# Where ScalarE's exponential stands in a unit of self attention: ahead of the copy and of the split, or behind them

## Chip, core and metric

The kernel runs on one core of one Trainium2 chip. The metric is the device time of one execution in microseconds, from the first to the last instruction of the core. A core has TensorE (PE, matrix products into the eight banks of PSUM), VectorE (DVE), ScalarE (ACT), GpSimd (POOL) and SyncE (SP, which here issues the large transfers). Each engine runs its own list of instructions in order; semaphores tie them together. An instruction that waits holds up all that stand behind it on its engine.

## What is computed

A decoder layer on 4 x 512 tokens of width 128: self attention with relative positions (16 heads of 8), cross attention to 77 tokens, a mixture of 8 experts, with a layer norm after each. The change is in self attention, which is:

```python
q = (xn @ Wq + bq).reshape(b, s, H, HD)
k = (xn @ Wk + bk).reshape(b, s, H, HD)
val = (xn @ Wv + bv).reshape(b, s, H, HD)
p = (pe @ Wpos).reshape(s, H, HD)
AC = jnp.einsum('bihd,bjhd->bhij', q + u, k)
BD = jnp.einsum('bihd,jhd->bhij', q + v, p)
BD = _relative_shift(BD)
attn = jax.nn.softmax((AC + BD) / math.sqrt(d), axis=-1)
out = jnp.einsum('bhij,bjhd->bihd', attn, val).reshape(b, s, d)
out = out @ Wf + bf
```

`_relative_shift` moves each row of BD by its own amount. The kernel does it by writing BD to DRAM with one pitch and reading it back with another.

## The kernel before

The kernel is written engine by engine, with semaphores by hand. Self attention is a loop over units. An iteration (`it`, 16 in all) is one sequence of the batch and a group of four heads; it has 16 units (`k` = 0 to 15), four blocks of 128 queries for each of the four heads. There are N = 256 units, and the step number s = 16 it + k runs on all engines alike. A unit's stages are spread over steps:

- `positions(n)` on TensorE (L610): two matmuls for one block of queries and two heads, the product BD, into the two PSUM banks psD. It is issued at even steps, for the pair n = 14 + s/2; the first 14 pairs (EARLY) are done ahead of the loop. There are 128 pairs, so the last one is issued at s = 226.
- `row_pair(n)` on ScalarE (L370), "the copy": it takes psD to `staged` in SBUF, from which SyncE writes to DRAM (L244, L246) and reads back shifted into `bd` (L268). psD is a single buffer: `positions` waits for `s_row` of the copy before. A copy that begins to refill a `staged` buffer waits for the write of that buffer to have landed (`w_land`).
- `content(n)` on TensorE (L624): the product AC, each step.
- `negate(n)` on VectorE (L471): minus the scaled sum of AC and BD, and its smallest value. `shift(n)` takes that value away, on VectorE for even units (L477), on GpSimd for odd ones (L305).
- `turn(n)` on TensorE (L632), at step n + 3: four transposes into one of two banks psT.
- `exp(n)` on ScalarE (L377), at step n + 3: the exponential of psT to `probT`. `turn(n)` waits for `exp(n - 2)`.
- `weigh` on TensorE (L648), at steps of k = 1, 5, 9, 13: 32 small matmuls of the probabilities with the values; `out_T` and `norm` on VectorE, `turn_out` on TensorE (L655) at k = 7 and 15.
- `project` on TensorE (L592) at k = 0 and 6: queries and keys of later iterations, to the bank psG. ScalarE's `high` (L361), "the split", takes the high part of such a projection at k = 1, 3 and 7; VectorE's `stack` (L450) adds the rest at k = 2, 4 and 8. `high` at k = 3 waits for the stack of k = 2. `positions` at k = 4 waits for the stack `qvs` that an earlier iteration made at its k = 2 (`stack_no(it - 2, FOR_BD)`; the pairs run 14 ahead, so it is the one just made).

On TensorE a pair of steps is: positions, content, turn, (project); content, turn, (weigh or turn_out). On ScalarE a step is, before: the copy (at even s), the split (at k = 1, 3, 7), the exponential.

Of the kernel before, what the change touches and what calls it, by code (L numbers as in the profile page):

```python
# [30 lines left out]
LAG = 3  # L31
# [58 lines left out]
def self_attention(nc, t, ident, epsc, attn, psum, xr, c, c_loaded):  # L90
    with ExitStack() as ctx:
# [113 lines left out]
        def stack_no(it, kind):  # L205

            return 5 + 3 * it + {FOR_BD: 0, FOR_Q: 1, FOR_K: 2}[kind] - 2 * (it == ITS - 2)

        def projection_no(it, kind):

            return 3 + 2 * it + (kind == FOR_K) - (it == ITS - 2)

        def pair_place(n):

            it, k = n // (UNITS // 2), n % (UNITS // 2)
            return it, k // QB, k % QB
# [15 lines left out]
        with nc.Block() as block:  # L232
# [118 lines left out]
            @block.scalar  # L351
            def _(act):
                def high(m, made, kind, g, bank=psG):

                    col = 1 if kind == FOR_K else 0
                    act.wait_ge(s_proj, made + 1)
                    if kind == FOR_Q:
                        act.wait_ge(s_stk, m)
                    elif m >= 2:
                        act.wait_ge(s_stk, m - 1)  # L360
                    act.activation(hi[:, m % 2, :], bank, ACT.Identity, bias=biasm[:, g, kind:kind + 1],  # L361
                                   scale=lom[:, col:col + 1]).then_inc(s_high, 1)

                def row_pair(n):
                    it, hp, r = pair_place(n)
                    act.wait_ge(s_d, n + 1)
                    if r == 0 and it:
                        act.wait_ge(w_land[2 * hp], 32 * it)
                        act.wait_ge(w_land[2 * hp + 1], 32 * it)
                    act.activation(staged[:, 2 * hp:2 * hp + 2, r, 1:ROW], psD, ACT.Copy).then_inc(s_row, 1)  # L370

                def exp(n):
                    blk = n // 4
                    act.wait_ge(s_tr, n + 1)
                    if n % QB == 0 and blk >= 2:
                        act.wait_ge(s_pv, blk - 1)
                    act.activation(probT[:, blk % 2, n % 4, :, :], psT[n % 2].rearrange("p (j i) -> p j i", j=QB),  # L377
                                   ACT.Exp, scale=-1.0).then_inc(s_exp, 1)

                def first_high(m):  # L380
                    made, kind, it, bank = FIRST_STACKS[m]
                    high(m, made, kind, it % HG, bank)

                def pos_high(g):
                    act.wait_ge(pp, g + 1)
                    act.activation(posh[:, g, :], psA[POS_BANK[g]], ACT.Identity, scale=lom[:, 1:2]).then_inc(ph, 1)

                def rows_T(q):
                    act.wait_ge(tp, q + 1)
                    act.activation(xnT[:, q * S:(q + 1) * S].rearrange("e (p t) -> e t p", t=QB),  # L390
                                   psA[X_BANK[q]].rearrange("e (t p) -> e t p", t=QB), ACT.Identity,
                                   bias=gb[:, 1:2], scale=gb[:, 0:1]).then_inc(xe, 1)

                def root(n, tiles):
                    act.wait_ge(stat, tiles.stop)
                    act.activation(rstd[:, tiles], mv[:, tiles, 1], ACT.Sqrt, bias=epsc[:, 0:1]).then_inc(sq, 1)

                for dst, src, done in ((lom[:], t["lom"], pos_in), (gb[:], t["gb"], id_in), (peT, t["peT"], pos_in),
                                       (wposc, t["wposC"], pos_in)):
                    act.dma_start(dst, src).then_inc(done, 16)  # L400
                for q in (1, 3):
                    act.dma_start(x[:, 4 * q:4 * q + 4, :],
                                  t["x"][q].rearrange("(p t) d -> p t d", t=QB)).then_inc(x_in[q], 16)
                act.wait_ge(epsm, 1)
                act.activation(rstd[:, 0:1], epsc[:], ACT.Sqrt).then_inc(warm, 1)
                act.wait_ge(warm, 1)
                root(1, slice(0, QB))
                act.wait_ge(id_in, 32)
                rows_T(0)
                act.wait_ge(pos_in, 16 * 3)  # L410
                pos_high(0)
                act.wait_ge(bs, 5)
                first_high(0)
                root(2, slice(QB, NT))
                row_pair(0)
                row_pair(2)
                first_high(1)
                row_pair(4)
                first_high(2)
                row_pair(6)  # L420
                first_high(3)
                first_high(4)
                pos_high(1)
                pos_high(2)
                row_pair(8)
                pos_high(3)
                row_pair(10)
                for q in range(1, B):
                    rows_T(q)
                row_pair(12)  # L430
                for s in range(N + LAG):
                    it, k = s // UNITS, s % UNITS
                    if k % 2 == 0 and EARLY + s // 2 < N // 2:
                        row_pair(EARLY + s // 2)
                    if it + 2 < ITS and k in (1, 3):
                        kind = FOR_BD if k == 1 else FOR_Q
                        high(stack_no(it, kind), projection_no(it, FOR_Q), kind, (it + 2) % HG)
                    if it + 1 < ITS and k == 7:
                        high(stack_no(it, FOR_K), projection_no(it, FOR_K), FOR_K, (it + 1) % HG)
                    if s >= LAG:  # L440
                        exp(s - LAG)

            @block.vector
            def _(v):
# [1335 lines left out]
```

## Time and profile before

| | us |
|---|---|
| three runs | 723.66, 730.73, 731.84 (median 730.73) |
| profiled execution | 725.53, its span 723.8 |
| stretch of the loop's position pairs | about 40 to 364 |

```profile
PE 665.4 (92%) x5628; PEld 494.1 (68%) x5628; DVE 551.8 (76%) x1351; ACT 563.5 (78%) x875; POOL 345.8 (48%) x344
PE   4889999999999999999998788999689999999993
ACT  3668778788887888878865578998478999999993
PEclk9989999999999999999999999999869999999997
DMA  3799999999999999999992200000004122122101
L370 ACT ACTIVATE staged<-psum 128x1024 f32<-128x1024 f32 x121 | 124.3, 1027 | 54.6 <-PE psum L610 48.4
L377 ACT ACTIVATE probT<-psum 128x512 f32<-128x512 f32 x256 | 149.8, 597 | 17.2 <-PE psum L632 15.2
L610 PE MATMUL psum<-pos,qvs 32*128 32x512 f32 x256 | 64.6, 509 | 17.3 <-issue 10.6
```

The first line gives busy time, share of the span and number of instructions of each engine (PEld is TensorE's loading of weights, beside its matmuls). The next four cut the span into 40 slices of 18 us, with the busy share in tenths; PEclk is the granted clock of TensorE, DMA the share of the 16 transfer engines. The last three are groups of instructions: line, engine, what they write and read, count; busy us in all and mean ns of one; the idle time of the engine ahead of them and what ended most of it. "issue" stands where the profile shows nothing that was waited for.

### The profile page before, as it was taken

The numbers are of one execution on the slowest core, as the hardware profiler recorded it, in microseconds if no ns is written. First come the engines' busy times: TensorE is split into PE (matmuls) and PEld (weight loads), VectorE is DVE, ScalarE is ACT, GpSimd is POOL, SyncE is SP. The second block draws the span as 40 slices with busy tenths as digits, with TensorE's granted clock in tenths as the row PEclk, the third lists the DMA queues.
The fourth block names the chain that finished last, engine by engine and source line by source line (L and its number), as shares of the span: only waits on it lengthen the run. The fifth ranks groups of instructions, "written<-read, shape, count | busy, mean of one in ns | idle before, by whom it ended". The sixth has DMA issues, their size and how long they took to land. (4 is left out here: it accounts for less than half of the span.)

```text
span 723.8 us, 16269 instructions
## 1 busy us (share of the span) xinstructions
PE 665.4 (92%) x5628; PEld 494.1 (68%) x5628; DVE 551.8 (76%) x1351; ACT 563.5 (78%) x875; POOL 345.8 (48%) x344
## 2 busy tenths in 40 slices
PE   4889999999999999999998788999689999999993
PEld 1356666676666766667677546888668888888882
DVE  5667777778777787777887498886765887787877
ACT  3668778788887888878865578998478999999993
POOL 4537766777667776777778413225000332133300
PEclk9989999999999999999999999999869999999997
DMA  3799999999999999999992200000004122122101
GB/s 127 297 376 356 392 389 401 400 386 403 393 394 383 380 393 384 381 393 372 394 376 106 60 1 1 1 0 1 1 1 149 65 83 87 30 87 87 58 0 59
DMA packets 34433, 156.48 MB, mean 216 GB/s; under 512 B 5995, under 2 KB 12447, under 8 KB 16959
## 3 DMA queue, kind: packets, MB, share of 16 engines
q1 hardware_dynamic: 33503, 154.56, 56.2%
q10 hardware_dynamic: 864, 1.05, 0.5%
q8 instruction: 40, 0.66, 0.4%
q14 instruction: 26, 0.21, 0.1%
HBM read 83.04 MB, written 72.56 MB: 215 GB/s over the span
## 5 line engine op out<-in xcount | busy, mean ns | idle before, releaser
L305 POOL TENSOR_SCALAR neg<-neg,nmax 128x512 f32<-128x512 f32 x128 | 214.2, 1674 | 98.0 <-DVE nmax L471 95.0
L471 DVE CUSTOM_DVE_ANT_0 neg<-psum,bd 128x512 f32<-128x512 f32 x256 | 175.4, 689 | 78.3 <-PE psum L624 76.3
L370 ACT ACTIVATE staged<-psum 128x1024 f32<-128x1024 f32 x121 | 124.3, 1027 | 54.6 <-PE psum L610 48.4
L377 ACT ACTIVATE probT<-psum 128x512 f32<-128x512 f32 x256 | 149.8, 597 | 17.2 <-PE psum L632 15.2
L632 PE MATMUL psum<-ident,neg 128*128 128x128 f32 x1024 | 155.3, 274 | 2.5 <-POOL neg L305 2.1
L632 PEld LDWEIGHTS psum<-ident,neg 128*128 128x128 f32 x1024 | 126.6, 141 | 30.6 <-issue 8.0
L624 PE MATMUL psum<-ksz,qus 128*128 128x512 f32 x256 | 135.5, 529 | 0.0
L1525 DVE TENSOR_TENSOR hl<-hf,hh 128x512 fp32r<-128x512 f32 x128 | 93.8, 738 | 37.9 <-ACT hh L1474 35.3
L1470 ACT ACTIVATE hf<-psum,b 128x512 f32<-128x512 f32 x128 | 88.2, 689 | 12.5 <-PE psum L1621 5.5
L1474 ACT ACTIVATE hh<-psum,b 128x512 fp32r<-128x512 f32 x128 | 87.3, 682 | 0.0
L610 PE MATMUL psum<-pos,qvs 32*128 32x512 f32 x256 | 64.6, 509 | 17.3 <-issue 10.6
L624 PEld LDWEIGHTS psum<-ksz,qus 128*128 128x128 f32 x256 | 48.6, 190 | 37.2 <-issue 33.9
L648 PE MATMUL psum<-probT,vz 128*32 128x128 f32 x2048 | 69.2, 276 | 0.7 <-ACT probT L377 0.7
L477 DVE TENSOR_SCALAR neg<-neg,nmax 128x512 f32<-128x512 f32 x128 | 65.5, 512 | 0.0
L1369 POOL COPY b2e<-b 128x1 f32 (+1 forms) x8 | 3.9, 482 | 117.5 <-DVE part L1548 70.2
L648 PEld LDWEIGHTS psum<-probT,vz 128*32 128x32 f32 x2048 | 52.0, 109 | 11.5 <-issue 10.4
L610 PEld LDWEIGHTS psum<-pos,qvs 32*128 32x128 f32 x256 | 24.6, 189 | 47.2 <-issue 35.2
L361 ACT ACTIVATE hi<-psum,biasm,lom 128x512 fp32r<-128x512 f32 x48 | 37.3, 777 | 19.8 <-DVE qvs L450 12.2
L1621 PE MATMUL psum<-x2Th,w1h 128*128 128x512 f32 x126 | 50.3, 399 | 2.0 <-ACT hh L1474 1.6
L1640 PE MATMUL psum<-hh,w2h 128*128 128x512 f32 x128 | 50.8, 397 | 0.0
L1640 PE MATMUL psum<-hl,w2h 128*128 128x512 f32 x128 | 50.1, 392 | 0.0
L1640 PE MATMUL psum<-hh,w2l 128*128 128x512 f32 x128 | 50.1, 391 | 0.0
(169 smaller groups left out, 1080.5 us busy)
## 6 DMA issues: line engine op xcount, KB each, us to landing
bd_rows<-staged SPq DMA_DIRECT2D x64, 1026.0 KB, 6.8
bd<-bd_rows SPq DMA_DIRECT2D x64, 1024.0 KB, 10.0
share<-gate_rows SPq DMA_DIRECT2D x8, 1024.0 KB, 4.7
bd_rows<-staged SPq DMA_DIRECT2D x64, 64.1 KB, 7.6
w<-in_w SPq DMA_DIRECT2D x16, 256.0 KB, 3.0
out<-final SPq DMA_DIRECT2D x4, 256.0 KB, 2.2
wst<-in_wst SPq DMA_DIRECT2D x1, 520.0 KB, 6.8
xr<-in_x SPq DMA_DIRECT2D x2, 256.0 KB, 5.4
```

The source lines that it names most:

```text
L305: pool.tensor_scalar(neg[:, n % NEGS, :], neg[:, n % NEGS, :], nmax[:, n % NEGS:n % NEGS + 1], None, ALU.subtract).then_inc(s_sub, 1)
L370: act.activation(staged[:, 2 * hp:2 * hp + 2, r, 1:ROW], psD, ACT.Copy).then_inc(s_row, 1)
L377: act.activation(probT[:, blk % 2, n % 4, :, :], psT[n % 2].rearrange("p (j i) -> p j i", j=QB), ACT.Exp, scale=-1.0).then_inc(s_exp, 1)
L471: v.tensor_tensor_reduce(neg[:, n % NEGS, :], psA[n % 2], bd[:, h % RING, n % QB, :], -SCALE, HUGE, ALU.add, ALU.min, nmax[:, n % NEGS:n % ...
L610: last = pe.matmul(bank[:, a, :], qvs[band, it % 2, r * P:(r + 1) * P], pos[band, it % HG, :], start=True, stop=True)
L624: pe.matmul(psA[n % 2], qus[:, it % 3, r * P:(r + 1) * P], ksz[:, it % 2, h, :], start=True, stop=True).then_inc(s_ac, 1)
L632: last = pe.transpose(psT[n % 2][:, j * P:(j + 1) * P], neg[:, n % NEGS, j * P:(j + 1) * P], ident[:])
L648: last = pe.matmul(psO[BAND * r:BAND * r + BAND, 0:P], vz[:, it % 2, j, h, :], probT[:, blk % 2, r, j, :], start=j == 0 and h % 2 == 0, st ...
L1470: act.activation(hf[:, c, :], psum[:, c, :], ACT.Gelu_apprx_tanh, bias=w.b1[:, par, c:c + 1]).then_inc(s["gelu"], 1)
L1474: act.activation(hh[:, k % 2, c, :], psum[:, c, :], ACT.Gelu_apprx_tanh, bias=w.b1[:, par, c:c + 1]).then_inc(s["gelu_high"], 1)
L1525: v.tensor_tensor(hl[:, k % 2, c, :], hf[:, c, :], hh[:, k % 2, c, :].bitcast(F32), ALU.subtract).then_inc(s["gelu_low"], 1)
L1640: last = pe.matmul(psum[:, bankY + k % YS, :], parts[0][a][:, par, c, :], parts[1][x][:, k % 2, c, :], start=c == 0 and (a, x) == PASSES[0 ...
```

## The change

In ScalarE's loop the call of `exp(s - LAG)` goes from the end of a step to its start. Nothing else in the kernel is touched.

```diff
                 row_pair(12)
                 for s in range(N + LAG):
                     it, k = s // UNITS, s % UNITS
+                    if s >= LAG:
+                        exp(s - LAG)
                     if k % 2 == 0 and EARLY + s // 2 < N // 2:
                         row_pair(EARLY + s // 2)
                     if it + 2 < ITS and k in (1, 3):
@@ -437,8 +439,6 @@
                         high(stack_no(it, kind), projection_no(it, FOR_Q), kind, (it + 2) % HG)
                     if it + 1 < ITS and k == 7:
                         high(stack_no(it, FOR_K), projection_no(it, FOR_K), FOR_K, (it + 1) % HG)
-                    if s >= LAG:
-                        exp(s - LAG)
```

ScalarE's order at the start of the loop and through its steps k = 0 to 6, as it stood, is this (`hi` is a split, `staged` a copy, `probT` an exponential; x2 are two in a row):

```order
26 L370 ACTIVATE staged<-psum 128x2x512
27 L361 ACTIVATE hi<-psum,biasm,lom 128x512
28 L377 ACT_TABLE_LOAD
29 L377 ACTIVATE probT<-psum 128x512
30 L370 ACTIVATE staged<-psum 128x2x512
31 L377 ACTIVATE probT<-psum 128x512 x2
32 L370 ACTIVATE staged<-psum 128x2x512
33 L377 ACTIVATE probT<-psum 128x512
34 L361 ACTIVATE hi<-psum,biasm,lom 128x512
35 L377 ACTIVATE probT<-psum 128x512
```

Row 27 is the split of step 3, rows 28 and 29 the exponential of that step, 30 the copy of step 4, 31 the exponentials of steps 4 and 5. The same place of ScalarE's list in the changed kernel:

```order
26 L370 ACTIVATE staged<-psum 128x2x512
27 L377 ACT_TABLE_LOAD
28 L377 ACTIVATE probT<-psum 128x512
29 L361 ACTIVATE hi<-psum,biasm,lom 128x512
30 L377 ACTIVATE probT<-psum 128x512
31 L370 ACTIVATE staged<-psum 128x2x512
32 L377 ACTIVATE probT<-psum 128x512 x2
33 L370 ACTIVATE staged<-psum 128x2x512
34 L377 ACTIVATE probT<-psum 128x512
35 L361 ACTIVATE hi<-psum,biasm,lom 128x512
```

The table load and the first exponential (rows 27 and 28) now stand ahead of the split, and the exponential of step 4 (row 30) ahead of that step's copy (row 31). From there on the pattern of kinds reads alike, but each exponential is of one place later: of the two between two copies, the first now belongs to the odd step and the second to the even step after it. TensorE, VectorE, GpSimd and SyncE have the same lists as before.

## Rows read from the trace of the kernel before

**Rows 1.** Windows, one iteration: each engine's busy us, clock, DMA share, GB/s.

```profile
core 0: us, PE busy (x) PEld busy (x) DVE busy (x) ACT busy (x) POOL busy (x), PEclk, DMA share, GB/s
202.26:224.89 22.63, 21.89 (x231) 15.56 (x230) 17.71 (x50) 18.45 (x28) 16.31 (x15) 1.00 1.00 392
```

**Rows 2.** Timeline of TensorE, position pairs of one iteration: start, duration, [idle before].

```profile
202.26 0.50 PE L610 MATMUL psum<-pos,qvs 32*128 32x512 f32 x2
...
206.09 0.50 PE L610 MATMUL psum<-pos,qvs 32*128 32x512 f32 x2
...
208.87 0.49 PE L610 MATMUL psum<-pos,qvs 32*128 32x512 f32 x2 [0.74 <-issue]
...
211.85 0.50 PE L610 MATMUL psum<-pos,qvs 32*128 32x512 f32 x2
...
214.78 0.50 PE L610 MATMUL psum<-pos,qvs 32*128 32x512 f32 x2
...
217.77 0.50 PE L610 MATMUL psum<-pos,qvs 32*128 32x512 f32 x2
...
219.74 0.49 PE L610 MATMUL psum<-pos,qvs 32*128 32x512 f32 x2
...
222.71 0.50 PE L610 MATMUL psum<-pos,qvs 32*128 32x512 f32 x2
...
224.89 0.50 PE L610 MATMUL psum<-pos,qvs 32*128 32x512 f32 x2
```

**Rows 3.** Waits: who waited for whom, us in all, times, longest.

```profile
ACT staged L370 <- PE psum L610: 48.4, 58, 3.5
...
ACT probT L377 <- PE psum L632: 15.2, 17, 1.5
...
PE psum L610 <- ACT staged L370: 3.2, 4, 1.0
```

**Rows 4.** Timeline of TensorE, first iteration, positions of k = 10 and 12.

```profile
57.43 0.50 PE L610 MATMUL psum<-pos,qvs 32*128 32x512 f32 x2
...
59.40 0.50 PE L610 MATMUL psum<-pos,qvs 32*128 32x512 f32 x2
```

**Rows 5.** Timeline of ScalarE, the copy of k = 10 there.

```profile
57.97 1.03 ACT L370 ACTIVATE staged<-psum 128x1024 f32<-128x1024 f32 x1 [0.85 <-PE psum L610]
```

**Rows 6.** Timeline of TensorE, first and second iteration, stalls and transposes.

```profile
46.27 0.57 PE L610 MATMUL psum<-pos,qvs 32*128 32x512 f32 x2 [1.01 <-issue]
...
50.11 0.79 PE L610 MATMUL psum<-pos,qvs 32*128 32x512 f32 x2
...
66.85 0.60 PE L632 MATMUL psum<-ident,neg 128*128 128x128 f32 x4
...
75.27 0.50 PE L610 MATMUL psum<-pos,qvs 32*128 32x512 f32 x2 [1.05 <-ACT staged L370]
...
76.03 0.60 PE L632 MATMUL psum<-ident,neg 128*128 128x128 f32 x4
...
86.81 0.50 PE L610 MATMUL psum<-pos,qvs 32*128 32x512 f32 x2 [0.62 <-ACT staged L370]
```

**Rows 7.** Timeline of ScalarE, second iteration: exponentials and copies back to back.

```profile
67.50 0.59 ACT L377 ACTIVATE probT<-psum 128x512 f32<-128x512 f32 x1
...
74.19 1.03 ACT L370 ACTIVATE staged<-psum 128x1024 f32<-128x1024 f32 x1 [1.76 <-DMA bd_rows<-staged]
75.11 1.08 ACT L377 ACTIVATE probT<-psum 128x512 f32<-128x512 f32 x2
76.06 1.05 ACT L370 ACTIVATE staged<-psum 128x1024 f32<-128x1024 f32 x1
```

**Rows 8.** Timeline of ScalarE, first iteration: a split and the table load.

```profile
46.27 0.78 ACT L361 ACTIVATE hi<-psum,biasm,lom 128x512 fp32r<-128x512 f32 x1 [1.35 <-DVE qvs L450]
47.06 1.28 ACT L377 ACT_TABLE_LOAD   x1
```

**Rows 9.** Windows, a stretch of the first iteration (columns as in rows 1).

```profile
46.00:50.00 4.00, 3.47 (x12) 2.31 (x12) 3.50 (x10) 3.70 (x5) 1.77 (x2) 0.57 1.01 365
```

## The prediction

> **What bounds the kernel now.** I first read the busy shares of the page: TensorE is busy nearly all the time, but the page calls that no proof of a peak, so I looked at one turn of the loop. Over the 22.63 us of a whole iteration (16 units) TensorE is busy 21.89, ScalarE 18.45, VectorE 17.71, at a granted clock of 1.00 [rows 1]. The starts of the position pairs on TensorE then show what each pair of units (steps s even, s+1) takes: 3.83, 2.78, 2.98, 2.93, 2.99, 1.97, 2.97 and 2.18 us for k = 0, 2, ... 14 [rows 2]. They repeat to 0.02 us in all later iterations. The reader is to see that only one start in eight has idle time ahead of it (0.74 us, k = 4): otherwise TensorE goes from one instruction to the next. The waits say the same from the other side: ScalarE waits 48.4 us for TensorE's positions, while TensorE waits for ScalarE's copies 3.2 us in all [rows 3]. The pairs differ by what else is in them: the 32 matmuls of `weigh` (1.01 us from their start to the next position pair) stand in those of k = 0, 4, 8, 12; a projection in k = 0 and 6; the pairs k = 10 and 14 have least, and are short.
>
> ScalarE has slack, but of one kind only. `positions` for the next pair writes the same two banks psD that the copy L370 empties, so it must wait for that copy. Now the copy begins as soon as the positions are done: in the pair k = 10 of the first iteration the positions start at 57.43, the copy at 57.97 (0.54 later) and ends at 59.00, beside content and transposes; TensorE reaches the next positions at 59.40 [rows 4, 5]. So 0.40 us are to spare even in the shortest pair.
>
> **The change.** No instruction is added or taken away on TensorE, VectorE, GpSimd or SyncE, no DMA either; ScalarE issues its instructions in another order. In steady pairs one thing moves: at an even step the order copy, exponential becomes exponential, copy. The exponential of unit s-3 waits for turn(s-3), which stands on TensorE behind positions and content of the same step. What is queued behind the waiting exponential is the copy, and who waits for the copy is the next `positions`, in order ahead of everything else on TensorE. So a closed ring comes into being, of which the present trace has every link:
>
> - position pair to the transposes behind it: 75.27 to 76.03, 0.76 us [rows 6];
> - start of the four transposes (66.85) to the start of an exponential that they released (67.50): 0.65 [rows 6, 7];
> - exponential to what follows at once on ScalarE: two exponentials at 75.11, the copy at 76.06, so 0.95 for two and 0.48 for one [rows 7]. One standing alone lasts 0.59 (67.50), so they overlap by 0.11;
> - start of a copy (74.19) to the position pair that waited for it (75.27): 1.08 [rows 6, 7].
>
> The ring is 0.76 + 0.65 + 0.48 + 1.08 = 2.97 us. It is a floor for a pair of units. A pair with more work than that on TensorE hides the delay wholly; one with less is stretched to 2.97. By the list of pairs [rows 2]: k = 0, 4, 8, 12 (3.83, 2.98, 2.99, 2.97) cost nothing, their cover being `weigh`; without it they too would go from about 2 to 2.97, a loss of 1 each. k = 6 (2.93) costs 0.04, its cover is the projection and the transposed output. k = 2 goes from 2.78 to 2.97, 0.19: its stall for the stack qvs lies inside the new one and isn't added. k = 10 goes from 1.97 to 2.97, **1.00**, and k = 14 from 2.18 to 2.97, **0.79**. An iteration becomes 22.63 + 2.02 = 24.65 us.
>
> How often: there are 128 position pairs, the first 14 ahead of the loop, so 114 in it, up to s = 226. Periods that end at such a pair: 14 of k = 10 and 14 of k = 14; of k = 2 and 6, 13 each that are regular (the first iteration is a start-up of its own). 14 x (1.00 + 0.79) + 13 x (0.19 + 0.04) = 28.1 us. After the last position pair ScalarE's order is the old one.
>
> Taken off: in the second iteration two copies wait for the write of their buffer to land, and TensorE then stands 1.05 and 0.62 us (75.27, 86.81) [rows 6]. The slower loop reaches these copies later (by 1.00 + 0.79 + 0.19 = 2.0 us at the first, and 0.9 more since the copy itself is later), so I let both vanish: -1.7. A term I leave at nothing: the table load. It stands between the copying part and the first exponential, 1.28 us long, after a split that had waited 1.35 for VectorE [rows 8]; now it comes ahead of that split and may use the wait. Bounds: 0 to -1.3.
>
> The splitting at k = 1, 3, 7 now comes behind the unit's exponential. For k = 1 the stack made from it is taken by VectorE only in step k = 2, behind the content there, and since pair k = 0 lasts 3.83 the split is over by then even if an exponential (0.59) and its wait stand ahead. That stack holds the position pair of k = 4 until 2.78 after that of k = 2, which stays under 2.97. In a pair of k = 2 ScalarE has exponential, copy, exponential, split; copy 1.08 ahead of the next position pair, 0.92 to the exponential (74.19 to 75.11), 0.48 to the split, which so starts 0.32 behind that pair's start and lasts 0.78 [rows 7, 8]. It is over at 1.10, and the next exponential is wanted at 0.76 + 0.65 = 1.41. Nothing is late. The writes to DRAM start some 0.9 us later after their positions; VectorE's waits name no landing of bd, and the slower loop adds 2 us an iteration, so I cost that at nothing.
>
> **Row against rule.** The ring holds the step from one ScalarE instruction to the next at 0.48 us [rows 7]. The Trainium skill (ScalarE: Activation LUTs, What ACT_TABLE_LOAD costs) gives an activation with immediate scale 186 ns plus 0.833 ns per element and an overlap of about 93 ns, which is 0.52 us for 512 elements. By that the ring would be 3.01, as an estimate from this page: 0.04 more on seven pairs of 14 iterations, some 4 us more in all. The row is of this kernel and I keep it.
>
> **Sum.** The profiled execution took 725.5 us (span 723.8). 725.5 + 28.1 - 1.7 = 751.9. The median of the three runs, 730.7, lies 5.2 above that execution, their lowest (723.7) 1.8 below it. I forecast **754**, between 752 and the 757 that the median would give.
>
> **Rivals.**
> - *Not slower: transfers pace the loop.* The DMA share of the iteration is 1.00 at 392 GB/s [rows 1]. If the rows' way through DRAM set the 22.63 us, TensorE's new stalls would fall into time that is waited for anyway, and the kernel would stay at 725 to 731. It decides where the transfers of an iteration need over 24.65 us. For it speaks that share; against it that TensorE has no gap for VectorE's input from bd, the periods are TensorE's own work to 0.02 us [rows 2], and the list of waits has no line of VectorE for such a landing. 5 in 100, in which I also count a gain from psT coming free earlier (in the loop TensorE hardly ever waits for an exponential; the exponentials wait 15.2 us for transposes [rows 3]).
> - *The change does less than it says.* ScalarE's ring could be shorter than its links added up, since each comes from another place, or startup gains more. With 2.80 instead of 2.97, k = 2 and 6 cost nothing, k = 10 and 14 0.83 and 0.62: 20 us, and with the median's offset left out and the table load hidden 725.5 + 20 - 1.7 - 1.3 = 742. 5 in 100 for under 743.
> - *The clock falls.* In the first iteration TensorE stood 1.01 us ahead of a position pair, after a pair with one set of transposes, and the granted clock of 46 to 50 was 0.57, thus mostly the level of 1.2 GHz; the pair without `weigh` lasted 3.84 (46.27 to 50.11) [rows 6, 9]. The new stall of k = 10 is as long. Against it: the pair k = 2 of each iteration has the same work as k = 10 and a stall of 0.74 behind it, and the iteration stays at 1.00 [rows 1, 2]; and after the 1.05 ahead of 75.27 the transposes still follow in 0.76, as at the full clock [rows 6]. A fall in each iteration over two such pairs would cost 2 x (3.84 - 2.97) = 1.7 us, 24 us in 14: 778 with the forecast; in a few iterations it stays within the range. 10 in 100 for over 772. The Trainium skill (TensorE: Matmul & The Clock Gate, A second HAM failure mode: psum-queue depth-cycling) tells of this: short idles between groups of matmuls, from cycling through PSUM, that make the clock swing. By that rule this rival would be the likeliest, as nearly the whole loop gets such idles; the trace agrees only for the first iteration.
> - *The forecast:* 80 in 100, 743 to 772.
>
> **The numbers.** The bounds of the ring, 2.80 and 3.05 (0.08 more on seven pairs of 14 iterations, 8 us), give 742 and 760; the offset of the median adds 5, falls of the clock in a few iterations the rest: **743 to 772**. A measurement of this kernel can tell about 1% from no change. Slower by over 1%: the forecast, the clock, and nearly all of the shorter ring, 0.95. Within 1%: 0.04. Faster: 0.01.
>
> **What would show it.** In the profile after: position pairs at 2.97 us or just over in k = 2, 6, 10, 14, and 3.83 for k = 0; an iteration of 24.6 to 24.9; about 40 us of TensorE's idle time ahead of L610 in place of the present, put to the copy L370 (0.2 to 1.0 each); the exponential's wait for L632 up from 15.2 to over 60 and the copy's own wait for L610 near nothing; clock 1.00 in the loop; cross attention and experts as before. It would be wrong if the pair k = 10 stayed under 2.5 us (the ring isn't there), or if content matmuls there take 0.79 instead of 0.50 (the clock).

## The result, and the profile after

| | before | after |
|---|---|---|
| median | 730.4 us (4 runs, 723.7 to 731.8) | 755.1 us (4 runs, 754.0 to 756.5) |
| ratio | 1 | 1.036, 95% interval 1.033 to 1.039 |
| span of the profiled execution | 723.8 us | 752.6 us |

The kernel is 3.6% slower; 754 (743 to 772) was forecast. The page after, in its first parts and the three groups of the loop:

```profile
PE 667.4 (89%) x5628; PEld 496.3 (66%) x5628; DVE 550.3 (73%) x1351; ACT 561.0 (75%) x875; POOL 346.4 (46%) x344
...
PE   4888989898888989898988887999789999999993
...
PEclk9599999999999999999999989999969999999997
DMA  3899999899989999998997020000003211222101
...
L377 ACT ACTIVATE probT<-psum 128x512 f32<-128x512 f32 x256 | 153.4, 600 | 107.1 <-PE psum L632 105.7
...
L370 ACT ACTIVATE staged<-psum 128x1024 f32<-128x1024 f32 x121 | 123.6, 1021 | 10.2 <-PE psum L610 10.2
...
L610 PE MATMUL psum<-pos,qvs 32*128 32x512 f32 x256 | 63.9, 503 | 43.4 <-ACT staged L370 38.9
```

Nothing does more work: the busy times of all engines are those of before within 2.5 us. What changed is who waits. The exponential waits 105.7 us for the transposes (15.2 before), the copy only 10.2 for the positions (48.4 before), and TensorE stands 38.9 us for the copy (3.2 before) [rows 3]. TensorE's row of slices goes from nines to a mixture of eights and nines.

One iteration by the windows, and the position pairs in it, to be laid beside [rows 1, 2]:

```profile
192.27:217.00 24.73, 22.06 (x234) 15.55 (x230) 17.62 (x49) 18.24 (x28) 16.35 (x15) 1.00 0.93 353
```

```profile
192.27 0.50 PE L610 MATMUL psum<-pos,qvs 32*128 32x512 f32 x2
195.34 0.50 PE L610 MATMUL psum<-pos,qvs 32*128 32x512 f32 x2 [1.03 <-ACT staged L370]
198.32 0.50 PE L610 MATMUL psum<-pos,qvs 32*128 32x512 f32 x2
201.29 0.50 PE L610 MATMUL psum<-pos,qvs 32*128 32x512 f32 x2
204.26 0.50 PE L610 MATMUL psum<-pos,qvs 32*128 32x512 f32 x2
207.23 0.49 PE L610 MATMUL psum<-pos,qvs 32*128 32x512 f32 x2 [0.93 <-ACT staged L370]
210.19 0.50 PE L610 MATMUL psum<-pos,qvs 32*128 32x512 f32 x2
213.16 0.50 PE L610 MATMUL psum<-pos,qvs 32*128 32x512 f32 x2 [0.71 <-ACT staged L370]
217.00 0.50 PE L610 MATMUL psum<-pos,qvs 32*128 32x512 f32 x2
```

The first pair is k = 2 (3.07 us), then 2.98, 2.97, 2.97, 2.97, 2.96, 2.97, and k = 0 with 3.84. Seven of eight pairs now have nearly one length. Those of k = 4, 8 and 12 had it before by their own work, and k = 6 almost (2.93); k = 2, 10 and 14, with 2.78, 1.97 and 2.18, have come up to it. That is the sign of a ring that sets the pace. The three stalls that the rows name (1.03, 0.93, 0.71) stand where the work is short. The granted clock is 1.00, and the transfers fall from 392 to 353 GB/s, as they would if they follow the loop and don't lead it.

### The profile page after: what moved, and what is told of

It is laid out like the page before. It is cut to its first block and busy times, and to the rows that moved or that the text cites. A ratio compares the mean times of both kernels' runs of the same rounds, so it can differ in the third digit from the quotient of the medians.

```text
span 752.6 us, 16269 instructions
## 1 busy us (share of the span) xinstructions
PE 667.4 (89%) x5628; PEld 496.3 (66%) x5628; DVE 550.3 (73%) x1351; ACT 561.0 (75%) x875; POOL 346.4 (46%) x344
## 5 line engine op out<-in xcount | busy, mean ns | idle before, releaser
L377 ACT ACTIVATE probT<-psum 128x512 f32<-128x512 f32 x256 | 153.4, 600 | 107.1 <-PE psum L632 105.7
L370 ACT ACTIVATE staged<-psum 128x1024 f32<-128x1024 f32 x121 | 123.6, 1021 | 10.2 <-PE psum L610 10.2
L610 PE MATMUL psum<-pos,qvs 32*128 32x512 f32 x256 | 63.9, 503 | 43.4 <-ACT staged L370 38.9
L610 PEld LDWEIGHTS psum<-pos,qvs 32*128 32x128 f32 x256 | 24.4, 186 | 74.8 <-ACT staged L370 46.3
L477 DVE TENSOR_SCALAR neg<-neg,nmax 128x512 f32<-128x512 f32 x128 | 62.2, 486 | 0.0
L648 PEld LDWEIGHTS psum<-probT,vz 128*32 128x32 f32 x2048 | 52.0, 109 | 11.5 <-issue 10.2
L1621 PE MATMUL psum<-x2Th,w1l 128*128 128x512 f32 x126 | 49.7, 395 | 0.0
```

Of the source, the lines that this page charges most:

```text
L610: last = pe.matmul(bank[:, a, :], qvs[band, it % 2, r * P:(r + 1) * P], pos[band, it % HG, :], start=True, stop=True)
L648: last = pe.matmul(psO[BAND * r:BAND * r + BAND, 0:P], vz[:, it % 2, j, h, :], probT[:, blk % 2, r, j, :], start=j == 0 and h % 2 == 0, st ...
L1621: last = pe.matmul(psum[:, c, :], parts[0][a][:, par, c * P:(c + 1) * P], parts[1][x][:, b * S:(b + 1) * S], start=(a, x) == PASSES[0], st ...
```

## The experiments

Each run is compared with the kernel before, in the same rounds on the same chip. The changed kernel itself was timed in other rounds, and the medians of the kernel before differ by up to 1.7 us from round to round; so a difference to the changed kernel's 755.1 is good to about 2 us, and the iterations say it more sharply. Lines of kernel.py shift by a few where an edit adds some (L613 is L610). First the change was taken apart.

**One half: exponential ahead of the split, copy still first.**

```diff
                         row_pair(EARLY + s // 2)
+                    if s >= LAG:
+                        exp(s - LAG)
                     if it + 2 < ITS and k in (1, 3):
...
-                    if s >= LAG:
-                        exp(s - LAG)
```

> Half of the change: in every step the copy stands first, as before, then the exponential, then the split (k = 1, 3, 7). The theory (a ring of positions, content, transposes, exponential and copy through the single buffer psD, 2.97 us long) has no part in this: the copy isn't delayed, so pairs stay at 1.97 (k = 10) and 2.18 (k = 14), and the profiled execution at 725 to 728, ratio 1.00. Rival (the split, which comes late behind the exponential, holds VectorE's stack and the position pair of k = 4): the pairs k = 2 or k = 0 grow by 0.5 to 0.6 us, 14 times 0.5 = 7 us or more, 733 and up.

Measured: 726.4 us, ratio 0.998 (0.995 to 1.000). This half is free, perhaps a little better than that.

**The other half: exponential ahead of the copy, behind the split.**

```diff
+                    if k % 2 == 0 and s >= LAG:
+                        exp(s - LAG)
                     if k % 2 == 0 and EARLY + s // 2 < N // 2:
                         row_pair(EARLY + s // 2)
...
-                    if s >= LAG:
+                    if k % 2 and s >= LAG:
                         exp(s - LAG)
```

> The other half: at even steps the exponential ahead of the copy, at odd steps the split ahead of the exponential, as before. The theory: this half makes the ring and all of the cost, so pairs at 2.97 for k = 10 and 14, 3.07 for k = 2, an iteration of 24.7 us, 752 to 756. Rival (part of the cost is the split's): at least 5 us less than the changed kernel's 755.

Measured: 757.5 us, ratio 1.040 (1.038 to 1.043). The whole cost is here, by the numbers a little more than the change as a whole, though the intervals (1.033 to 1.039 there) overlap. Its iteration is the same 24.75 us (196.73 to 221.48), and from k = 2 of the third iteration to the last position pair both kernels take 296.0 us: what this one has on top lies in its start.

**Which pairs pay.** The exchange was made at some steps only; the two kernels differ in the set of k:

```diff
+                    ahead = k in (0, 4, 8, 12)    # and (10, 14) in the other kernel
+                    if ahead and s >= LAG:
+                        exp(s - LAG)
                     if k % 2 == 0 and EARLY + s // 2 < N // 2:
                         row_pair(EARLY + s // 2)
...
-                    if s >= LAG:
+                    if not ahead and s >= LAG:
                         exp(s - LAG)
```

> Exponential first only in steps k = 0, 4, 8 and 12, whose pairs hold weigh's 32 matmuls; copy first in all others. The theory: these pairs last 2.97 to 3.83 on TensorE anyway, so the ring fits in and costs nothing: 725 to 728, ratio 1.00 to 1.005, though half of the exponentials and copies at even steps have changed places. Rival (each exchange costs alike, by a delay of the copy or of the DRAM writes behind it): half of the 24 to 28 us, 738 to 742.

> Exponential first only in steps k = 10 and 14, the two shortest pairs; copy first in all others. The theory: 14 times (1.00 + 0.79) = 25 us, nearly the whole cost from a quarter of the exchanges: 749 to 753. Rival (each exchange costs alike): a quarter of the cost, 732 to 734.

Measured: 728.9 us, ratio 1.001 (0.999 to 1.003) for the four covered pairs; 752.0 us, 1.032 (1.030 to 1.035) for the two short ones. Four exchanges an iteration are free and two cost 23 us. The position pairs of the second kernel are 0.93 and 0.72 us late, at k = 12 and k = 0, and nowhere else for this cause:

```profile
204.92 0.50 PE L613 MATMUL psum<-pos,qvs 32*128 32x512 f32 x2 [0.93 <-ACT staged L370]
207.91 0.50 PE L613 MATMUL psum<-pos,qvs 32*128 32x512 f32 x2
210.87 0.50 PE L613 MATMUL psum<-pos,qvs 32*128 32x512 f32 x2 [0.72 <-ACT staged L370]
```

So what an exchange costs is what its own pair lacks in TensorE's work, and not a share of a general delay.

**Is it a ring? The same small instruction inside and outside.** An added ScalarE instruction (128 columns from SBUF to an unused tile), in the changed kernel between exponential and copy, in the kernel before between copy and exponential:

```diff
                     if k % 2 == 0 and EARLY + s // 2 < N // 2:
+                        if s >= 4:
+                            act.wait_ge(s_extra, s // 2 - 1)
+                        act.activation(extra[:, s // 2 % 2, :], ident[:], ACT.Copy).then_inc(s_extra, 1)
                         row_pair(EARLY + s // 2)
```

The two lines that make `extra` and `s_extra` are left out here; in the kernel before the three lines stand behind `row_pair`.

> The changed kernel with one more small ScalarE instruction, a copy of 128 columns from SBUF to an unused tile, between exponential and copy at each even step. By the durations of 512 and 1024 columns (0.60 and 1.03 us) it lasts about 0.27 us, less the overlap of 0.11, so 0.16 to 0.2 a time. The theory: it stands in the ring, which is now the bound in seven of eight pairs, so it costs its time in all seven: 7 x 14 x 0.16 to 0.2 = 16 to 20 us, 771 to 776. Rival (only the short pairs are bound by the ring, those with weigh by TensorE with slack): 3 or 4 of eight, 7 to 11 us.

> The kernel before with the same extra instruction, between copy and exponential at each even step. The theory: there is no ring; the copy isn't delayed, and ScalarE has idle time in each pair: 725 to 728, ratio 1.00, for the same added work that costs 16 to 20 us in the changed kernel. Rival (ScalarE's sum of work decides): as much as there.

Measured: 773.8 us against 755.1 of the changed kernel, 18.7 more (ratio to the kernel before 1.064, 1.058 to 1.069; 20 more by the two ratios); and 730.8 us, ratio 1.001 (0.999 to 1.004), for the same instruction in the kernel before. ScalarE's timeline in the first:

```profile
205.50 0.60 ACT L379 ACTIVATE probT<-psum 128x512 f32<-128x512 f32 x1 [0.97 <-PE psum L637]
206.00 0.30 ACT L440 ACTIVATE extra<-ident 128x128 f32<-128x128 f32 x1
206.19 1.02 ACT L372 ACTIVATE staged<-psum 128x1024 f32<-128x1024 f32 x1
```

It takes 0.30 us but moves the copy by 0.19 only; its pairs last 3.17 in place of 2.97 (204.10 less 200.92 is 3.18), and 7 x 14 x 0.19 = 18.6 us. That the pairs with `weigh` pay too shows that the ring, at 2.97, was level with their work.

**Cutting the ring on TensorE.** ScalarE's order was kept (the changed one in the first kernel, the old one in the second), and at even steps positions were issued behind content and transposes:

```diff
-                    if k % 2 == 0 and EARLY + s // 2 < N // 2:
-                        positions(EARLY + s // 2)
                     if s < N:
                         content(s)
                     if LAG <= s < N + LAG:
                         turn(s - LAG)
+                    if k % 2 == 0 and EARLY + s // 2 < N // 2:
+                        positions(EARLY + s // 2)
```

> The changed kernel with one move on TensorE: at even steps content and the transposes come first, the position pair behind them. The theory: positions then no longer stand in the ring between one copy and the transposes that its successor waits for; the exponential is over about when the positions are, the copy starts 0.54 us after the positions and the next ones come more than 2 us later. The stalls of 0.7 to 1.0 us end: 725 or less. The stall of 0.74 us ahead of k = 4 (stack qvs) should go too, as content and transposes (0.76 us) now cover it: an iteration of 21.9 us, 14 x 0.74 = 10 us less than before, about 715. Rival (the cost of the change is the copy's or the writes' own lateness, not the ring): stays at 745 to 755.

> The same move on TensorE, with ScalarE's order as before the change (copy, split, exponential). Now the exponential of unit s-3 stands behind a copy that waits for the later positions, so it ends about 2.05 us behind the positions' start, and the transposes two units later wait for it. The theory: the stall of k = 4 goes (10 us less) and short waits for psT come in the short pairs: 716 to 722, a little above the same move with the exponential first. Rival (ScalarE's order doesn't matter in this order of TensorE): both equal within 1 us.

Measured: 726.0 us, ratio 0.996 (0.993 to 0.999), with the changed order; 758.7 us, 1.041 (1.038 to 1.044), with the old one. The first shows the cause: with ScalarE's order exactly that of the changed kernel, the loss of 25 us is gone once positions aren't ahead of the transposes. Both runs missed a part of what was expected. The gain of 10 us didn't come, though the stall ahead of k = 4 went. TensorE, end of the pair k = 2 and pair k = 4:

```profile
206.56 0.60 PE L632 MATMUL psum<-ident,neg 128*128 128x128 f32 x4
206.91 0.48 PE L624 MATMUL psum<-ksz,qus 128*128 128x512 f32 x1
...
207.75 0.50 PE L610 MATMUL psum<-pos,qvs 32*128 32x512 f32 x2
208.18 0.50 PE L624 MATMUL psum<-ksz,qus 128*128 128x512 f32 x1
208.52 0.60 PE L632 MATMUL psum<-ident,neg 128*128 128x128 f32 x4
209.04 1.08 PE L648 MATMUL psum<-probT,vz 128*32 128x128 f32 x32
210.06 0.50 PE L624 MATMUL psum<-ksz,qus 128*128 128x512 f32 x1
210.40 0.60 PE L632 MATMUL psum<-ident,neg 128*128 128x128 f32 x4
210.92 0.50 PE L610 MATMUL psum<-pos,qvs 32*128 32x512 f32 x2
```

From the transposes to a content that follows it is 0.35 us (206.56 to 206.91), but 0.52 to `weigh` or to positions (208.52 to 209.04, 210.40 to 210.92). A pair with `weigh` now has two such steps in place of one, so it lasts 3.17 instead of 2.98; four of them take back what the stall gave (an iteration is 22.51, 22.65 before). And the second kernel fell into a ring of its own, through psT: here the exponential stands behind a copy that waits for late positions, and the transposes two units on need its bank. TensorE, then ScalarE:

```profile
208.58 0.50 PE L610 MATMUL psum<-pos,qvs 32*128 32x512 f32 x2
209.01 0.50 PE L624 MATMUL psum<-ksz,qus 128*128 128x512 f32 x1
209.34 0.60 PE L632 MATMUL psum<-ident,neg 128*128 128x128 f32 x4
209.70 0.48 PE L624 MATMUL psum<-ksz,qus 128*128 128x512 f32 x1
210.78 0.63 PE L632 MATMUL psum<-ident,neg 128*128 128x128 f32 x4 [0.60 <-ACT probT L377]
211.34 0.49 PE L610 MATMUL psum<-pos,qvs 32*128 32x512 f32 x2
```

```profile
209.12 1.02 ACT L370 ACTIVATE staged<-psum 128x1024 f32<-128x1024 f32 x1 [1.18 <-PE psum L610]
210.04 1.08 ACT L377 ACTIVATE probT<-psum 128x512 f32<-128x512 f32 x2
```

Positions 208.58, copy 209.12, exponential 210.04, transposes 210.78, positions 211.34. I had named this wait and priced it at a few us in all; it makes the pair 2.76 us (208.58 to 211.34) instead of 1.97. Neither order of ScalarE is the better one: each fits one order of TensorE. Each order of TensorE with the order of ScalarE that doesn't fit it costs about 4%.

**Trying to keep only the gain.** Positions behind content and transposes at k = 4 alone, with ScalarE's old order, with the exponential first at k = 4, and in the changed kernel; and in the changed kernel at k = 0, 4, 8, 12. The edit is the one above with

```diff
+                    late = k in (4,)    # (0, 4, 8, 12) in the last
+                    if not late and k % 2 == 0 and EARLY + s // 2 < N // 2:
+                        positions(EARLY + s // 2)
                     if s < N:
                         content(s)
                     if LAG <= s < N + LAG:
                         turn(s - LAG)
+                    if late and k % 2 == 0 and EARLY + s // 2 < N // 2:
+                        positions(EARLY + s // 2)
```

> The kernel before (ScalarE's old order), with the position pair behind content and transposes at k = 4 only. What moving it everywhere taught: where weigh stands right ahead, content after weigh costs 0.2 us more a pair, and ScalarE's old order makes a second ring through psT in the pairs without weigh. At k = 4 neither applies (weigh is behind it, in the same pair). The theory: the stall of 0.74 for the stack qvs is covered by content and transposes, nothing else changes: 14 x 0.74 = 10 us less, about 715 to 717 for a profiled execution, ratio 0.985 to 0.987. Rival (the stall only moves, to the content of k = 4 or to psT): ratio 0.997 to 1.00.

> As the run before it, with the exponential ahead of the copy at k = 4 alone. With the positions behind the transposes there, the exponential is over when the positions are, so the theory has both orders equal: ratio 0.985 to 0.987 again. Rival (the exponential's place matters there too): over 2 us apart.

> The changed kernel, with the position pair behind content and transposes at k = 4 only. The theory: the ring is cut in one pair of eight. The pair k = 2 stays at 3.07, as its copy still comes late, but that of k = 4 then needs only 2.2 instead of 2.98 (positions to positions without content and transposes of its own step): 14 x 0.76 = 11 us less than the changed kernel, 743 to 746. Rival (the cost doesn't come from positions standing ahead of the transposes): 752 to 756.

> The changed kernel with ScalarE's new order whole, and the position pair behind content and transposes at k = 0, 4, 8, 12, the steps that no weigh stands right ahead of. The theory: two pairs together then last max(2.97, short pair + 0.76) + the other - 0.76: k = 2 and 4 3.07 + 2.22 (before 5.76), 6 and 8 3.69 + 2.22 (5.92), 10 and 12 2.97 + 2.2 (4.94), 14 and 0 2.97 + 3.07 (6.01); together 0.2 us an iteration less than before, so 722 to 724, 30 us under the changed kernel. Rival (content behind weigh costs 0.2 here too, as in the run with all positions moved): 725 to 736.

Measured: ratios 1.001 (1.000 to 1.003) and 1.000 (0.998 to 1.002) for the first two, so the rival held: the stall only moved. ScalarE and TensorE of the first show where to:

```profile
211.39 0.78 ACT L361 ACTIVATE hi<-psum,biasm,lom 128x512 fp32r<-128x512 f32 x1 [0.76 <-DVE qvs L450]
212.06 0.59 ACT L377 ACTIVATE probT<-psum 128x512 f32<-128x512 f32 x1
```

```profile
212.80 0.63 PE L632 MATMUL psum<-ident,neg 128*128 128x128 f32 x4 [0.42 <-ACT probT L377]
```

The split of k = 3 waits for VectorE's stack, and the exponential of that step stands behind it; it ends at 212.65, and the transposes that need its bank start at 212.80. The stack had two followers, positions at k = 4 and this chain, and only the first had been taken away. The exponential ahead of the split, which the first experiment found free, would take away the other; that combination wasn't run, and what it brings is open.

In the changed kernel, late positions at k = 4 give 749.0 us (ratio 1.027, 1.024 to 1.029), 6 less where 11 were expected; at k = 0, 4, 8 and 12, 732.9 us (1.005, 1.002 to 1.007), 22 less where 30 were. The direction is the ring's, the sizes fell short, as a late pair doesn't shrink to 2.2: it lasts 2.31 (content and transposes taken out are 0.34 and 0.35, not 0.76 together), and 2.46 at k = 4, where exponential, split and exponential stand ahead of the copy. By the iterations, 24.24 and 22.87 us against 24.73, the gains are 7 and 26 us.

## Why the prediction was right

By its own steps:

- *Only ScalarE's order counts, and the copy is what is queued behind the waiting exponential.* Shown: the half with the copy costs all, that with the split nothing.
- *The ring is 2.97 us.* Measured 2.96 to 2.98 in six pairs. Its links, added from four places of the old trace, hold one by one. From the position pair of k = 10 of the first iteration to that of k = 12, on TensorE and ScalarE in order of time:

```profile
55.84 0.50 PE L610 MATMUL psum<-pos,qvs 32*128 32x512 f32 x2
...
56.61 0.60 PE L632 MATMUL psum<-ident,neg 128*128 128x128 f32 x4
...
57.24 0.60 ACT L377 ACTIVATE probT<-psum 128x512 f32<-128x512 f32 x1 [0.97 <-PE psum L632]
57.74 1.02 ACT L370 ACTIVATE staged<-psum 128x1024 f32<-128x1024 f32 x1
...
58.81 0.50 PE L610 MATMUL psum<-pos,qvs 32*128 32x512 f32 x2 [0.93 <-ACT staged L370]
```

  That is 0.77 + 0.63 + 0.50 + 1.07 = 2.97, where 0.76 + 0.65 + 0.48 + 1.08 were taken. By the estimate from the Trainium skill (ScalarE: Activation LUTs, What ACT_TABLE_LOAD costs) the third would be 0.52; the trace lies nearer the row than the rule.
- *Pairs: 0.04, 1.00, 0.79 and none for those with `weigh`.* k = 6, 10 and 14 came as said. k = 2 was mis-sized: 3.07, not 2.97. There the step from the copy (70.50) to the positions of k = 4 (71.66) is 1.16, not 1.08 (second iteration). These positions alone also wait for `pl` and the stack, but VectorE's stack (L450) runs from 70.19 to 71.30, so it isn't late; where the 0.08 comes from stays open. The pair's 0.10 makes the iteration 24.73, not 24.65.
- *28.1 us less 1.7.* From the first position pair of the loop to the last it is 322.4 us before (41.40 to 363.78) and 347.3 after (42.06 to 389.35): 24.9, where 26.4 were forecast. From k = 2 of the third iteration on it is 12 x 2.09 = 25.1 (92.83 to 363.78 against 93.33 to 389.35). The start until there costs nothing (51.43 and 51.27), although by the forecast 3.8 us of the ring's stalls fall into it. Of these 1.8 are the two waits for landed writes, which vanished as said (pairs of 4.09 and 3.66 became 2.99 and 2.98). Another 2.2 come from the pairs k = 4 and 6 of the first iteration, 3.84 and 4.34 before and 2.97 each after. The kernel with exchanges at k = 10 and 14 alone has the old order there, and in its trace these pairs ran at the full clock: 3.65 and 2.83. So 1.7 of the 2.2 is the half clock that this execution of the kernel before had there, which the sum left out, and 0.5 is the changed order, within the 0 to -1.3 left for the table load.
- *The other 3.9 us of the span* (28.8 in all) are outside that stretch: 0.66 ahead of it, 0.63 to the last exponential, 2.6 in cross attention and experts, where the code is the same. I make no cause of them; the runs of one kernel lie that far apart. That 755.1 was measured for a forecast of 754 is thus in part luck: the loop gave 1.5 us less than its sum, the rest 3.9 more, and within 752 to 757 the forecast was placed by an offset between executions.
- *The clock doesn't fall in the loop.* It stays at 1.00 through the iteration although TensorE has 2.7 us of stalls in it. Nor does the first iteration bear out the reading that such a stall brought the half clock there: after the change the stall of 1.00 us ahead of its k = 4 (46.92) is followed by a granted clock of 1.00 (the window of 45 to 50 in the last section), and the half clock lies ahead of the loop. By the rule named with that rival (the Trainium skill, TensorE: Matmul & The Clock Gate, A second HAM failure mode: psum-queue depth-cycling) it would have been the likeliest, at about 778; the trace here doesn't follow it, with idles of 0.7 to 1.0 us every few microseconds.
- *Transfers don't pace the loop.* Their share falls to 0.93, and by TensorE's order alone the pace goes from 24.73 back to 22.51 with the same transfers.

## What to carry to other kernels

Before an instruction is put ahead of another on an in-order engine, look at what the first waits for and who waits for the second: if the one waits for work that stands behind the other's consumer, a ring is closed, and its length, added up from start-to-start steps in the trace, is a floor for each turn. The cost is the sum over turns of floor less own work, so list the turns one by one: here half of the exchanges were free, and two in eight cost nearly all. The order of two engines is chosen together: each of the two orders of ScalarE was right for one order of TensorE and 4% slow with the other.

## What the runs showed that was not expected

The stretch of half clock at the start is not the kernel's own. Before the loop both kernels run the same code, yet the windows after have:

```profile
20.00:25.00 5.00, 4.30 (x10) 1.57 (x10) 3.75 (x5) 3.32 (x5) 5.00 (x7) 0.50 0.74 302
...
45.00:50.00 5.00, 3.06 (x19) 2.01 (x19) 4.86 (x11) 4.79 (x7) 3.37 (x2) 1.00 1.00 392
```

and those before:

```profile
20.00:25.00 5.00, 4.30 (x10) 1.44 (x10) 3.75 (x4) 3.32 (x5) 5.00 (x7) 1.00 0.51 210
45.00:50.00 5.00, 3.74 (x15) 2.34 (x13) 4.50 (x12) 3.70 (x5) 2.75 (x3) 0.66 0.99 347
```

In the fourteen traces the level of 1.2 GHz in this start came anywhere between 15.9 and 58.9 us, for 7 to 27 us in all, and the loop's first position pair stood at 39.5 to 44.8 us. That is up to 5 us, 0.7% of the time, which no edit explains. Part of it evens out: in the kernel before and in those of the first and third experiment that pair stood at 41.40, 44.27 and 42.95, but k = 2 of the third iteration at 92.83, 92.78 and 93.03. A difference under 1% has to be read from the pairs of the loop, not from the span.
